# Spreading a bias row and a key row over the partitions by DMA, with new orders of work, in a graph-network and attention kernel

**Profiler page.** The page is one execution under the profiler, slowest core; times in us unless marked ns, Lnnn a source line. Parts: engine busy times, 40 slices in busy tenths (PEclk is TensorE's granted clock), DMA queues, the critical chain, the costliest instruction groups (busy, mean ns, idle before and its releaser), DMA issues.

```text
span 468.7 us, 7638 instructions
## 1 busy us (share of the span) xinstructions
PE 447.3 (95%) x2519; PEld 386.3 (82%) x2519; DVE 371.8 (79%) x928; ACT 355.6 (76%) x730; POOL 101.4 (22%) x158
## 2 busy tenths in 40 slices
...
GB/s 229 305 46 45 24 0 46 90 2 45 2 24 67 92 1 2 0 1 24 135 69 114 22 1 2 0 2 113 92 125 33 1 1 61 75 47 1 0 0 90
DMA packets 29546, 23.77 MB, mean 51 GB/s; under 512 B 2578, under 2 KB 25620, under 8 KB 29252
## 3 DMA queue, kind: packets, MB, share of 16 engines
...
...
## 4 chain that ended last, share of the span: by engine, by line
PE 72%; DVE 13%; ACT 9%; issue 4%; DMA 2%; POOL 1%; ACTq 0%; POOLq 0%; DVEq 0%
PE ps L1070 13%; PE ps L1072 13%; PE ps L1071 13%; PE ps L1150 7%; PE ps L1146 6%; PE ps L1147 6%; ACT gates L605 4%; PE ps L1240 2%; PE ps L1099 2%; PE ps L1083 2%; DMA x_in<-x 2%; PE ps L1260 1%; PE ps L1178 1%; DVE stats L881 1%; PE ps L1090 1%
## 5 line engine op out<-in xcount | busy, mean ns | idle before, releaser
L605 ACT ACTIVATE gates<-ps,lbias 128x256 f32<-128x256 f32 (+3 forms) x312 | 161.0, 569 | 24.4 <-PE ps L1150 20.8
L1070 PE MATMUL ps<-h_t,wl_s 128*128 128x256 f32 (+3 forms) x240 | 81.3, 339 | 1.5 <-DVE h_t L942 1.4
L1071 PE MATMUL ps<-h_t,wl_s 128*128 128x256 f32 (+3 forms) x240 | 78.9, 329 | 0.0
L1072 PE MATMUL ps<-h_t,wl_s 128*128 128x256 f32 (+3 forms) x240 | 78.8, 329 | 0.0
L1146 PE MATMUL ps<-rec,wl_s 128*128 128x256 f32 (+3 forms) x192 | 59.0, 313 | 1.4 <-DVE rec L853 1.4
L1147 PE MATMUL ps<-rec,wl_s 128*128 128x256 f32 (+3 forms) x192 | 58.8, 312 | 0.0
L683 ACT ACTIVATE gates<-cell 128x512 f32<-128x512 f32 (+3 forms) x88 | 45.1, 521 | 10.7 <-DVE cell L836 9.3
L1150 PE MATMUL ps<-rec,wl_s 128*128 128x256 f32 (+3 forms) x192 | 52.7, 315 | 0.2 <-DVE rec L874 0.2
L1070 PEld LDWEIGHTS ps<-h_t,wl_s 128*128 128x128 f32 x240 | 45.5, 190 | 7.6 <-DVE h_t L942 1.9
L1072 PEld LDWEIGHTS ps<-h_t,wl_s 128*128 128x128 f32 x240 | 45.4, 189 | 3.2
L1071 PEld LDWEIGHTS ps<-h_t,wl_s 128*128 128x128 f32 x240 | 45.5, 189 | 2.9
...
## 6 DMA issues: line engine op xcount, KB each, us to landing
...
```

The source lines that it names most:

```text
L605: act.activation(gates[:, s, g, 0:w], gate_bank(p, t, k, i, g)[:, 0:w], ACT.Tanh if g == GG else ACT.Sigmoid, bias=lbias[:, 0, p - 1, g:g ...
L1070: mm(o, l[HI], r[HI], start=start, stop=False)
L1071: mm(o, l[HI], r[LO], start=False, stop=False)
L1072: return mm(o, l[LO], r[HI], start=False, stop=stop)
```

**Timings so far.**

- median of three runs: 470.74 us
- the profiled execution, its own time: 470.97 us
- its span in the trace: 468.7 us
- TensorE (PE) busy: 447.3 us, 95%
- TensorE weight loads (PEld) busy: 386.3 us, 82%
- VectorE (DVE) busy: 371.8 us, 79%
- ScalarE (ACT) busy: 355.6 us, 76%
- GpSimd (POOL) busy: 101.4 us, 22%
- TensorE busy from 22.5 to 32 us: 9.15 of 9.50 us
- TensorE busy from 440 to 469 us: 19.09 of 29.00 us
- mean granted TensorE clock: 0.995 of full speed
- the chain that ended last: PE 72%; DVE 13%; ACT 9%; issue 4%; DMA 2%

**Computes.**

```python
# x: (16, 512, 128), adj: (512, 512), float32
h = relu(einsum('ts,bsh->bth', adj, x @ Wg0 + bg0))
h = relu(einsum('ts,bsh->bth', adj, h @ Wg1 + bg1))
for p in 1..4:                      # windows of p tokens, LSTM over each window
    last = lstm_last(Wih[p-1], Whh[p-1], bih[p-1], bhh[p-1], windows(h, p))
    h[:, p-1::p] = last
x = layernorm(x + h)
# edge attention: 256 edges (src, dst), 4 heads, softmax over the edges of one src
e = einsum(leaky_relu(Xq[:, src] + Xq[:, dst], 0.2), a) + log(adj[src, dst] + 1e-8)
Y = segment_sum(softmax_by_src(e) * Xv[:, dst], src)
x = layernorm(x + Y @ W_out.T)
```

**Modification.** The DMAs of `b_gnn1` and `edge_row` read their row with a partition step of zero, so that all 128 partitions of the target receive it. The two products with ones, their two PSUM claims, the copy of the bias out of PSUM and the memset of the row of ones are gone; the key row is computed on all partitions, in another place of the same scratch. `row_sums` is now signalled by the last row-sum product. All six lists of jobs are replaced; the openings of three are shown.

```diff
@@ PE_ORDER @@
-    U0@0 W@12 U1@3 Z0@4 U2@5 Z1@6 Y0@7 U3@0 Y1@1 Z2@2 H0@3 Z3@4 1: U0@6 0: Y3@5 Y2@7 1: U1@0 0: H1@1 1: Z0@4 Z1@2 0:
-    H2@3 P@5 H3@7 1: U2@0 0: E@61 L100@243 L101@572 1: Y0@4 0: L102@573 L103@162 1: Z2@5 U3@7 0: L200@302 L201@163
-    1: Y1@7 2: U0@6 1: Z3@1 0: LN@3 L210@0265 1: Y2@4 0: L211@2065 2: Z0@7 0: L301@304 2: U1@2 1: Y3@6 0: L300@531
...
+    U0@0 W@1 U1@2 Z0@3 Z1@4 U2@5 Y0@6 U3@7 Z2@1 Y1@0 1: U0@2 0: Z3@3 Y2@4 1: U1@5 0: Y3@6 H1@1 1: Z0@7 Z1@0 0: H3@3
+    H2@2 H0@5 1: U2@6 0: E@17 L101@405 L100@234 1: Y0@0 0: L102@253 1: Z2@1 0: L103@746 1: U3@2 0: L200@576 L201@345
+    2: U0@7 1: Y1@6 0: LN@3 1: Z3@2 0: L210@5471 1: Y2@0 0: L211@3476 2: Z0@5 0: L301@103 2: U1@7 1: Y3@4 0:
...
@@ ACT_ORDER @@
-    X0 CA0 CA1 CA2 CA3 X1 U0 W X2 U1 X3 Z0 1: X0 0: U2 Z1 Y0 1: X1 0: U3 Y1 LW H0 Z3 Z2 1: U0 X2 0: Y3 Y2 1: U1 X3
-    0: H1 1: Z1 0: H2 1: Z0 0: H3 1: U2 2: X0 0: i100 g100 i101 g101 o100 o101 i102 g102 o102 TC102 TC100 TC101 R100
...
+    X0 CA0 CA1 CA2 CA3 X1 W X2 U0 U1 X3 Z0 Z1 1: X0 0: U2 Y0 1: X1 0: U3 Z2 Y1 LW Z3 1: X2 U0 U1 X3 0: Y2 Y3 H1 1:
+    Z0 Z1 0: H3 H2 H0 1: U2 2: X0 0: i101 g101 i100 o101 g100 o100 i102 TC101 g102 TC100 TC102 R100 i103 R101 o103
...
@@ DVE_ORDER @@
-    CA0 CA1 CA2 CA3 U0 W Z0 U1 Z1 Y0 U2 YL0 Y1 Z2 U3 YL1 Z3 LW Y3 Y2 H0 YL3 YL2 1: U1 U0 0: KEYS 1: Z1 0: H1 1: Z0
-    0: H2 P H3 E 1: Y0 0: C100 C101 C102 1: U2 0: S100 S101 S102 D100 D101 C103 D102 EA 1: U3 0: S103 1: Z2 0: D103
...
+    CA0 CA1 CA2 CA3 W U0 U1 Z0 Z1 Y0 U2 YL0 Z2 Y1 U3 YL1 Z3 Y2 LW 1: U0 0: Y3 1: U1 0: YL3 1: Z0 0: H1 1: Z1 0: YL2
+    KEYS P H0 H2 H3 E C101 1: U2 0: C100 S101 C102 S100 1: Z2 0: D100 D101 S102 C103 D102 S103 EA C200 D103 1: U3 Y0
...
@@ build @@
-        edgerow_i = early[0:1, 1024:1024 + E].bitcast(i32)
+        edgerow_i = early[:, 1024:1024 + E].bitcast(i32)
         edge_i = early[:, 1536:1540].bitcast(i32)
...
             .rearrange("p (a s n) -> p a s n", a=2, s=SKIPS)
-        ones1 = cell[0:1, 0, 0:128]
         ones_r = rec[:, 0, HI, 0:128]
...
+            def to_all(row):
+                return bass.AP(row.tensor, row.offset, [[0, 128], list(row.ap[-1])])
+
             def first_loads():
...
                 load_x(2, 0)
-                sp.dma_start(b1_t[0:1, :], b_gnn1).then_inc(S["ld_b"], 16)
+                sp.dma_start(b1_t[:, :], to_all(b_gnn1)).then_inc(S["ld_b"], 16)
                 sp.dma_start(small[:, 0:1], b_gnn0).then_inc(S["ld_b"], 16)
...
                 sp.dma_start(edge_i, edge_col).then_inc(S["ld_edge"], 16)
-                sp.dma_start(edgerow_i, edge_row).then_inc(S["ld_edge"], 16)
+                sp.dma_start(edgerow_i, to_all(edge_row)).then_inc(S["ld_edge"], 16)
                 sp.wait_ge(S["adj_split"], NC)
...
             pool.memset(rec[:, 0, HI, :].bitcast(f32), 1.0).then_inc(S["ones_r"], 1)
-            pool.memset(ones1, 1.0).then_inc(S["ones_r"], 1)
             pool.memset(eps8[:, :], LOG_EPS).then_inc(S["cleared"], 1)
...
                 dve.wait_ge(S["row_sums"], 1)
-                TS(br_t[:, :], bank(job, 0), small[:, 0:1], None, ALU.mult)
-                link(dve.tensor_copy(b1_t[:, :], bank(job, 1)[:, 0:D]))
+                link(TS(br_t[:, :], bank(job, 0), small[:, 0:1], None, ALU.mult))
                 dve.tensor_copy(small[:, 16:17], small[:, 1:2]).then_inc(S["bias_terms"], 1)
...
-            row = tmp[0:1, 0:E]
+            row = tmp[:, E:2 * E]
             key = small[:, 2:4]
...
                 link(TS(row, row, float(E), None, ALU.mult))
-                TT(row, row, C(C_IOTA, C_IOTA + E)[0:1, :], ALU.add).then_inc(S["keyed"], 1)
+                link(TT(row, row, C(C_IOTA, C_IOTA + E), ALU.add))
...
-                dve.wait_ge(S["keys_spread"], 1)
                 rank = small[:, 4:6]
                 for c in range(EC):
-                    link(TS(tmp[:, 0:E], bank(job)[:, 0:E], key[:, c:c + 1], None, ALU.is_lt))
+                    link(TS(tmp[:, 0:E], row, key[:, c:c + 1], None, ALU.is_lt))
                     link(dve.reduce_sum(rank[:, c:c + 1], tmp[:, 0:E], AX.X))
...
-                    pe.wait_ge(S["ones_r"], 2)
+                    pe.wait_ge(S["ones_r"], 1)
                     for _ in range(WARM_START):
...
                 if kind == "W":
-                    pe.wait_ge(S["ld_b"], 96)
-                    mm(bank(job, 1)[:, 0:D], ones1, b1_t[0:1, :], start=True, stop=True)\
-                        .then_inc(S["row_sums"], 1)
-                elif kind == "P":
-                    pe.wait_ge(S["keyed"], 1)
-                    mm(bank(job)[:, 0:E], C(C_ONES, C_ONES + 128)[0:1, :], tmp[0:1, 0:E],
-                       start=True, stop=True).then_inc(S["keys_spread"], 1)
+                    continue
                 elif kind == "E":
...
                             for hl in (HI, LO):
-                                mm(bank(("W", "", 0), 0), ones_r, adj_s[:, hl, c, :],
-                                   start=(c == 0 and hl == HI), stop=(c == NC - 1 and hl == LO))
+                                ins = mm(bank(("W", "", 0), 0), ones_r, adj_s[:, hl, c, :],
+                                         start=(c == 0 and hl == HI), stop=(c == NC - 1 and hl == LO))
+                            if c == NC - 1:
+                                ins.then_inc(S["row_sums"], 1)
                 elif kind == "Z":
...
```

More of the change, by code:

```diff
@@ L77 @@
 PE_ORDER = """
-    U0@0 W@12 U1@3 Z0@4 U2@5 Z1@6 Y0@7 U3@0 Y1@1 Z2@2 H0@3 Z3@4 1: U0@6 0: Y3@5 Y2@7 1: U1@0 0: H1@1 1: Z0@4 Z1@2 0:
-    H2@3 P@5 H3@7 1: U2@0 0: E@61 L100@243 L101@572 1: Y0@4 0: L102@573 L103@162 1: Z2@5 U3@7 0: L200@302 L201@163
-    1: Y1@7 2: U0@6 1: Z3@1 0: LN@3 L210@0265 1: Y2@4 0: L211@2065 2: Z0@7 0: L301@304 2: U1@2 1: Y3@6 0: L300@531
-    2: Z1@0 0: L311@4253 L310@1024 2: U2@6 0: L321@5370 L320@1425 L400@370 2: U3@4 0: L401@125 L410@7302 N0@4 N1@1
-    L411@5307 L420@2650 N2@4 L421@3756 L430@0231 L431@7650 1: H2@4 H0@3 0: N3@1 1: H1@6 H3@7 2: Y0@5 Y1@0 1:
@@ L83 @@
[L83 to L92, removed]
@@ L93 @@
-    L301@507 2: O0@1 3: L300@426 2: O1@3 O2@0 O3@5 3: L311@7124 L310@6307 L321@1245 L320@6307 L401@214 N0@5 L400@630
-    N1@7 N2@1 L411@4253 L410@6024 L421@5310 L420@6235 L431@1407 OX2@3 L430@2651 NP1@4 OX1@0 GM0@7265 NP0@1 GM1 GM2
-    GX2 GX1 GX0 GX3 Q0@4 Q1@1 LG@6 SD SC V1@2 OX0@7 OX3@54 V0@1 AB1@2 AB0@6 MW0@1 MW1@2 OE0 O0 OE1 O1 OE2 O2 OE3 O3
+    U0@0 W@1 U1@2 Z0@3 Z1@4 U2@5 Y0@6 U3@7 Z2@1 Y1@0 1: U0@2 0: Z3@3 Y2@4 1: U1@5 0: Y3@6 H1@1 1: Z0@7 Z1@0 0: H3@3
+    H2@2 H0@5 1: U2@6 0: E@17 L101@405 L100@234 1: Y0@0 0: L102@253 1: Z2@1 0: L103@746 1: U3@2 0: L200@576 L201@345
@@ new lines @@
+    2: U0@7 1: Y1@6 0: LN@3 1: Z3@2 0: L210@5471 1: Y2@0 0: L211@3476 2: Z0@5 0: L301@103 2: U1@7 1: Y3@4 0:
+    L300@612 L311@0371 2: Z1@2 0: L310@6430 2: U2@5 0: L321@1762 L320@4301 L400@762 L401@340 2: U3@1 0: L410@6723
+    N0@4 N1@0 L411@1627 L420@3062 N2@1 L421@7053 L430@6217 L431@5032 1: H3@4 H1@1 0: N3@6 1: H0@7 H2@5 2: Y0@3 Y1@0
+    1: L101@246 2: Z2@1 1: L100@753 2: Z3@4 1: L102@026 L103@753 L200@240 2: Y3@6 3: U1@4 1: L201@207 0: GX1@3 GX0@1
+    GX2@5 GX3@2 1: L210@6730 L211@2673 0: Q1@0 Q0@4 3: Z1@5 1: L301@216 0: SC@7 3: U3@0 U0@4 1: L300@261 0: V1@3 1:
@@ new lines @@
+    L311@5706 2: Y2@1 0: V0@3 AB0@2 AB1@5 1: L321@7063 L310@5104 0: MW0@7 MW1@6 1: L400@325 L320@1047 0: O0@2 O3@3
+    1: L401@510 3: Z0@6 0: O1@4 O2@7 1: L410@2510 3: U2@6 1: L411@4725 L420@0137 N0@4 L421@2501 N1@3 L430@7420 N2@1
+    L431@5347 2: H2@2 1: N3@0 2: H3@1 H0@5 H1@3 3: Y0@4 Y1@7 2: L100@026 L102@153 L101@042 L103@761 L200@530 3: Z2@4
+    1: GX2@2 GX0@7 3: Z3@6 2: L201@135 1: GX1@0 GX3@6 3: Y3@3 2: L210@1756 L211@1754 L301@601 1: Q0@2 Q1@7 3: Y2@5
+    2: L300@406 1: SC@2 2: L311@1740 1: V1@6 V0@1 2: L310@7243 1: AB0@1 AB1@6 2: L321@2347 1: MW1@0 MW0@5 2:
@@ new lines @@
+    L320@1264 1: O2@3 2: L401@705 L400@126 1: O1@4 O0@3 O3@0 2: L410@5712 L411@6451 L420@3276 L421@4510 N2@3
+    L430@2764 N1@5 L431@1320 N0@7 3: H2@6 2: N3@4 3: H0@1 H3@5 H1@3 L102@207 L100@461 L101@532 L103@074 L201@615 2:
+    GX2@2 GX3@3 GX0@7 GX1@0 3: L200@614 2: Q1@3 Q0@2 V0@0 V1@6 SC@7 3: L210@1432 L211@5607 2: AB1@3 AB0@2 MW1@1
+    MW0@4 3: L301@605 2: O1@3 3: L300@271 2: O0@4 O3@0 O2@6 3: L311@5372 L310@1465 L321@3720 L320@4165 L401@372 N0@0
+    L400@416 N1@5 N2@3 L411@7201 L410@4627 L421@0136 L420@4210 L431@3765 OX2@4 L430@2103 NP1@7 OX1@6 GM0@5120 NP0@3
@@ L96 @@
+    GM1 GM2 GX2 GX1 GX0 GX3 Q0@7 Q1@3 LG@2 SD SC OX3@15 V0@0 OX0@7 V1@3 AB1@2 AB0@3 MW0@0 MW1@2 OE1 O1 OE0 O0 OE2 O2
+    OE3 O3
 """
 ACT_ORDER = """
-    X0 CA0 CA1 CA2 CA3 X1 U0 W X2 U1 X3 Z0 1: X0 0: U2 Z1 Y0 1: X1 0: U3 Y1 LW H0 Z3 Z2 1: U0 X2 0: Y3 Y2 1: U1 X3
-    0: H1 1: Z1 0: H2 1: Z0 0: H3 1: U2 2: X0 0: i100 g100 i101 g101 o100 o101 i102 g102 o102 TC102 TC100 TC101 R100
-    o103 R101 i103 g103 R102 i200 1: U3 0: TC103 g201 R103 i201 o201 g200 o200 TC200 2: X2 0: R200 TC201 2: U0 0:
@@ L101 @@
[L101 to L125, removed]
@@ L126 @@
```

(87 more changed lines are left out.)

4 lines of the change are left out of this document (2 added, 2 removed).

**Forecast.** TensorE was taken to bound the kernel, busy for 447.3 of 468.7 us. The terms -1.38 - 0.3 + 0.6 - 0.1 gave about -1.2 us, hence 469.5 us, 8 in 10 between 468.0 and 471.1.

**Effect.** The edit hardly moved the run time (-0.17%).

The changed kernel takes 469.94 us (median of 16 runs, 469.39 to 471.07); the kernel before, run beside it, 470.77 us (median of 16, 470.53 to 471.50). The ratio is 0.9983, with a 95% interval of 0.9975 to 0.9990: 0.83 us faster, the forecast having been 1.2 us. The span of the profiled execution is 467.7 us, 1.0 us less.

A forecast was written before the change was run, and what follows sets the result against it.

The forecast's parts named there:

- the tail of the last set and all the other reordering: Other orders, changing pairs of gates and the last set's tail: given no term, but said to widen the range.
- The removed products: TensorE's opening: removing the bias row's pair (0.76 us with its gap) and edge-key row's pair (0.62 us) saves 1.38 us.
- The wider DMAs: Spreading the two rows takes two wider DMAs of 64 and 128 KB; no term in the sum.
- late DMAs as its rival: VectorE gets bias terms late, holding the first two rows' first-weight products about 2 us: 471.9 us; slower by over 0.2%: 0.15.
- The third x "released some 3 us earlier": ScalarE's opening: converting the third x earlier releases it some 3 us sooner, so the transfer after it (7.05 us) starts earlier.
- the wait of 0.35 us that was to close: TensorE's gap of about 0.3 us before the second layer's products at 24.15 us should close: -0.3 us.
- The second row's products with the first weight directly behind the first row's: TensorE's opening: their input needs 1.32 us, the first row's products cover about 0.68 us; new wait, +0.6 us.
- The smaller memset: Ahead of the warm-up products, it may return 0.1 us.

**Why the prediction was right in its number and wrong in its reasons.**

The prediction was 469.5 us with a range of 468.0 to 471.1; measured were 469.94 us, 0.83 us under the kernel before. Direction and range hold, but that the forecast gain of 1.2 us lies near the measured one is luck: the terms that it was added up from did not reach the end of the changed kernel. The step that failed is the one that got no term: the tail of the last set and all the other reordering were priced at nothing. **The tail is where the measured gain comes from.**

- **Main cause: exp's place in ScalarE's list.** In the last set ScalarE used to copy one half of V, load its function table for exp (1.28 us), and then compute exp, with exp's input ready 1.2 us before exp began. The new list has exp ahead of the V copies, so that the load runs while ScalarE waits for the scores. Exp moves from 446.56 to 445.37 us and the products that need it from 451.44 to 450.38 us; behind them the kernel takes 17.3 us in both traces. This swap alone, in the kernel before, took the time to 0.9988 of before (0.9980 to 0.9997), 0.6 us. With exp and the products for V put back to their old places in the changed kernel, on both engines, the ratio was 0.9997 (0.9988 to 1.0006), and the gain was gone. The remaining 0.2 us is argued from traces only: with the swap alone the products that spread the weights started 0.3 us later than in the changed kernel, held up by others that write a bank of V. In "ScalarE: Activation LUTs", section "What ACT_TABLE_LOAD costs", the Trainium skill has about 1283 ns for one load whatever the set; every trace of this case has 1.28 us. The same section adds about 1380 ns of drain for every switch to a different set; in the trace of the kernel before the load starts 0.01 us behind the end of the copy ahead of it (445.25 us), and exp 1.30 us behind the load's start, so that no such drain shows here.
- **The removed products, forecast at -1.38 us: mis-sized, and their time did not reach the end.** The bias row's pair was put at 0.76 us, counted from 12.30 us, which is the start of a ScalarE activation and not of anything that the pair waited for. From the last pair of row-sum products to the next adjacency product it was 0.96 us and is now 0.45, so it returned 0.5 us. The key row's pair took 0.62 us. The first of them stands ahead of a wait that was there already, for set 1's first x: with the old orders the products of the second layer start 1.75 us after ScalarE takes x up, in every trace, however early TensorE is done before. With the new code and the old orders the time was 0.9997 of before (0.9989 to 1.0006).
- **The wider DMAs, priced at nothing in the sum: with the old orders they ate what was left.** The DMA engines are busy for 99% of the time between 8 and 22 us in the kernel before, and the key row of 128 KB is issued ahead of set 1's first x, for which ScalarE then stands. That x was taken up at 22.40 us in both traces with one-partition rows, and at 23.05 to 23.30 us in the five traces with the wide row ahead of it. With the row issued behind it instead, it was 22.67 us, and the kernel, otherwise the new code with the old orders, took 470.42 us instead of 470.96, 0.7 us under the kernel before that ran beside it. The prediction named late DMAs as its rival, but for the bias terms; those were there in time (the sum of the LSTM biases was made at 11.97 us), and the first product with the first weight started at 15.44 us instead of 15.93.
- **The third x "released some 3 us earlier": wrong.** Its conversion reuses the buffer of the first x and has to wait until the first row's products with adj are done (12.53 us, idle for 1.86 us before). It moved by 0.8 us, from 13.30. The x behind it was issued only 0.5 us earlier and landed 0.65 us later, and the wait of 0.35 us that was to close became one of 0.61 us, now before the third row's products with the first weight.
- **The second row's products with the first weight directly behind the first row's, forecast at +0.6 us: the wait came, its cost did not.** It was 0.83 us. Putting another job between them again removed it, but in that trace the next wait, for x, grew from 0.61 to 1.97 us; the time was 470.96 us, ratio 1.0009 (0.9986 to 1.0033), with no gain to be seen. This too stands ahead of the wait for x.
- **The smaller memset, forecast at -0.1 us: not seen.** The warm-up products start at 1.30 us instead of 1.44, but the first adjacency product at 8.14 instead of 7.94. In the traces of all kernels that start lies between 7.94 and 8.17 us, with and without the memset.

The changed kernel was still ahead by 0.8 us at 242 us and level at 337 us. What in the new order of the third set costs that was not tried; it stays open.
